# Node-tile work on TensorE moved behind an edge tile's chain, and ScalarE's copies of the sums moved ahead of its node-tile work, in a graph layer kernel

## The chip, the cores and the metric

One core of one Trainium2 chip. The metric is the device time of one launch in microseconds (us), the median of several runs; lower is better. The profile is that of one execution, taken by the hardware profiler. Engines are called TensorE (PE in the rows, its weight loads PEld), VectorE (DVE), ScalarE (ACT), GpSimd (POOL) and SyncE (SP, which issues most DMAs).

## What is computed

A layer of a graph network over 6,250 nodes with 256 features and 106,250 edges that are sorted by their target node. Three parts are added up: graph attention, a linear-attention mixer, and a feed-forward part that only the better half of the nodes keeps. Cut to what matters:

```python
xn = layernorm(x)
# graph attention, 4 heads of 64
h = xn @ W
e = leaky_relu(a_src[src] + a_dst[dst], 0.2)
ex = exp(e - segment_max(e, dst)[dst])
gnn = sigmoid(segment_sum(ex * h[src], dst) / segment_sum(ex, dst) + bias)
# mixer: key softmax over the nodes, one context matrix per head, a gate
mix = (q @ context) * sigmoid(gelu(ln(xn) @ Wg1) @ Wg2) @ Wproj
x1 = x + gnn + mix
# feed-forward for the nodes with the highest routing weight
xn2 = layernorm(x1)
y = gelu(xn2 @ w1 + b1) @ w2 + b2
out = x1 + xn2 + selected * (y * weight)
```

## The kernel before, in words

Nodes are cut into 49 tiles of 128, edges into 52 tiles of 2,048 (16 columns of 128). A first stage (to about 190 us) normalises the nodes and makes the table `feat_d` of `h` and the source scores. The stage of this change is the last big one, from line 888 on. All five engines run the same numbered passes k = 0, 1, 2, ... In pass k the edge tile k is worked on, together with a few node tiles that lie some passes behind: `MERGE` works on node tile k-5, `SUM` on k-6, `FF1` and `GELU` on k-7, `OUT` on k-8 (lines 43 and 859 to 872). The first passes (0 to 4) also carry the mixer's context (`CONTEXT_A`, `CONTEXT_B`), which the change leaves where it was. Passes 52 to 54 have no edge tile; then comes the search for the routing threshold.

Each engine executes its own list of steps in the order in which `steps(...)` names them, pass after pass; nothing is reordered at run time. Engines meet through counting semaphores (`wait_ge`). The lists are the whole order of the work: there is no planner.

**The edge chain of pass k.** GpSimd gathers the 16 columns of source rows into `ring` (`fill`, L652), one indirect DMA for a column; `ring` has two halves, so the gather for tile k+2 may begin when the sums of tile k have read theirs. VectorE adds up the scores (`target_scores` L1107, `scores` L1118 to L1127; L1118 is the one that waits for the gathered rows, L1127 makes `lk`). TensorE turns them (`turn_scores`, L1496, into the PSUM bank `bk_t`), VectorE makes the segment maxima with two scans (`maxima`, L1135 and L1138), TensorE turns these back (`turn_maxima`, L1505), VectorE subtracts (`differences`, L1147 and L1151), ScalarE takes the exponentials (`exps`, L1353), VectorE scales the gathered rows by them (`messages`, L1164, four instructions), and TensorE adds them up in two halves (`first_sums`, `other_sums`, L1538). ScalarE copies each half out (`keep_sums`, L1372), SyncE stores it. `scores_ahead` (L1480) are small matmuls for the next tile.

**The node chain.** `project` (L1549) writes `bk_t` too; `sums` on VectorE (L1214 to L1226) reads it and ends with the variance; `inverse_root` on ScalarE (L1363 and L1365, a logarithm and an exponential, each with a load of its function table) answers; `normed` on VectorE (L1199 to L1208) waits for that and makes `xn2`; `turn_normed` (L1558) and `keep_turned` (L1393) turn it. One pass later `first_ff1` and `other_ff1` (L1566, two halves) multiply it by `w1`; `hidden` on ScalarE (L1400, a table load and eight Gelus) waits for the first half before its table load and for the second before its fifth Gelu; `ff2` (L1517) waits for all eight. `mixer` (L1459, L1467), `gates` (L1383, L1387) and `products` on VectorE (L1064) make what `project` reads in the next pass.

VectorE's list, which stays as it is, is in each pass: `target_scores`, `edge_hots`, `scores`, `outputs` (L1157), `products`, `maxima`, `differences`, `merge_weights`, `messages`, `hots_ahead` (L1071), `sums`, `merge` (L1171 to L1192), `normed`. So `normed` of one pass stands ahead of `target_scores` of the next.

Before, TensorE's and ScalarE's lists are:

```python
steps(pe, [CONTEXT_A(context), EDGES(turn_scores), FF1(first_ff1), EDGES(turn_maxima), SUM(project), FF1(other_ff1),
           EDGES(first_sums), EDGES(other_sums), AHEAD(scores_ahead), CONTEXT_B(context), FF1(ff2),
           FOLD(fold), MERGE(mixer), SUM(turn_normed), SEARCH(search)])
steps(act, [CONTEXT_A(context), EDGES(exps), MERGE(merge_exp), GELU(hidden), EDGES(keep_sums), CONTEXT_B(context),
            SUM(inverse_root), MERGE(gates), SUM(keep_turned)])
```

Of the kernel before, what the change touches and what calls it, by code (L numbers as in the profile page):

```python
# [73 lines left out]
def gps_layer(nc, x, src, dst, W, att_src, att_dst, gnn_bias, Wqkv, Wproj, bproj, ln_g, ln_b, Wg1, bg1, Wg2, bg2,  # L74
# [16 lines left out]
    with ExitStack() as ctx:  # L91
# [746 lines left out]
        def steps(eng, parts_of_body):  # L838

            loop_from = LAG_OUT + 2 + (LAG_OUT % 2)

            def body(k, u):
                for lo, hi, f in parts_of_body:
                    if lo <= (k if isinstance(k, int) else loop_from) < hi:
                        f(k - lo, (u - lo) % 2)
            for k in range(loop_from):
                body(k, k % 2)
            loop_to = NI - 2 - NI % 2  # L850
            with eng.Fori(loop_from // 2, loop_to // 2) as half:
                for u in range(2):
                    body(half * 2 + u, u)
            for k in range(loop_to, NT + LAG_FF1):
                body(k, k % 2)
# [3 lines left out]
        CONTEXT_A = lambda f: (0, 5, lambda k, u: f(2 * k + 1, u))  # L859
        CONTEXT_B = lambda f: (0, 4, lambda k, u: f(2 * k + 2, u))  # L860
# [4 lines left out]
        EDGES = lambda f: (0, NI, f)  # L865
        AHEAD = lambda f: (0, NI - 1, f)
        NODE_AHEAD = lambda f: (LAG_MERGE - 1, NT + LAG_MERGE - 1, f)
        MERGE = lambda f: (LAG_MERGE, NT + LAG_MERGE, f)
        SUM = lambda f: (LAG_SUM, NT + LAG_SUM, f)
        FF1 = lambda f: (LAG_FF1, NT - 1 + LAG_FF1, f)  # L870
        GELU = lambda f: (LAG_FF1, NT + LAG_FF1, f)
# [16 lines left out]
        with nc.Block() as block:  # L888
# [441 lines left out]
            def _(act):  # L1330
# [14 lines left out]
                def context(k, u):  # L1345
                    lo, hi = CHUNKS[k]
                    sweep(act, lo, hi, 4 if lo == 0 else 0, 1 if hi == NT else 0, context_tile, n=4)
# [47 lines left out]
                def hidden(i, u):  # L1395
                    if not known_below(i, 1):
                        act.wait_ge(S("ff2_done"), i)
                    for m in range(FT):
# [3 lines left out]

                renorm(0, 0)
                context(0, 0)
                steps(act, [CONTEXT_A(context), EDGES(exps), MERGE(merge_exp), GELU(hidden), EDGES(keep_sums), CONTEXT_B(context),
                            SUM(inverse_root), MERGE(gates), SUM(keep_turned)])

            @block.tensor
            def _(pe):
# [61 lines left out]
                def scores(k, u):  # L1471

                    pe.wait_ge(S("hotT_made"), k + 1)
                    pe.wait_ge(S(f"stat_in{u}"), 32 * (k - u) + 64)
                    if not known_below(k, 1):
                        pe.wait_ge(S("maxcol_made"), k)
                    for n in range(NB):
                        for j in range(TG):
                            q = j * GI + 2 * n
                            mm = T.matmul(bk_e[:, q * SPLIT:(q + 2) * SPLIT], hotT[:, (n * TG + j) * P:(n * TG + j + 1) * P],  # L1480
                                          stat[:, u, n, :], start=True, stop=True)
                    mm.then_inc(S("scores_done"), 1)
# [110 lines left out]
                def ties():  # L1593
# [4 lines left out]

                context(0, 0)
                scores(0, 0)  # L1600
                steps(pe, [CONTEXT_A(context), EDGES(turn_scores), FF1(first_ff1), EDGES(turn_maxima), SUM(project), FF1(other_ff1),
                           EDGES(first_sums), EDGES(other_sums), AHEAD(scores_ahead), CONTEXT_B(context), FF1(ff2),
                           FOLD(fold), MERGE(mixer), SUM(turn_normed), SEARCH(search)])


# [43 lines left out]
```

## Time and profile before

| | |
|---|---|
| median of 3 runs | 1402.17 us (1401.62 to 1403.92) |
| the profiled execution's own time | 1406.48 us |
| its span, first to last instruction | 1404.5 us |
| mean granted TensorE clock | 0.883 of full speed |
| data moved by DMA | 210.65 MB, mean 150 GB/s |

In a row of the timeline stand the start in us from the span's start, the length in us, the engine, the line, the operation, what it writes and reads, and how many instructions the row merges; in brackets the idle time of the engine ahead of it and what ended that. A merged row's length is from its first start to its last end. The execution's own time is 2 us longer than its span.

### The profile page before, as it was taken

Reading aid. Unit: us, or ns where it says so; the run is one execution under the profiler, and the core shown is the slowest. Engines: PE = TensorE matmul, PEld = TensorE weight load, DVE = VectorE, ACT = ScalarE, POOL = GpSimd, SP = SyncE. Lnnn points to the kernel's source line nnn. Section 1 sums busy time; section 2 is a strip of 40 time slices with the busy share of each in tenths; the row PEclk is TensorE's granted clock in tenths of the full one; section 3 lists DMA queues with packets and bytes.
Section 4 is the critical chain, followed back from the end, with each engine's and each line's share of the span. In section 5 each row is a group of like instructions: output and inputs, shape, how many; then the busy total and the mean of one; then the engine's idle time right before and its main releaser. Section 6 shows DMA issues by size and latency. Waiting matters only on the chain. (4 is left out here: it accounts for less than half of the span.)

```text
span 1404.5 us, 27080 instructions
## 1 busy us (share of the span) xinstructions
PE 1056.7 (75%) x6567; PEld 832.2 (59%) x6567; DVE 1081.5 (77%) x2779; ACT 561.0 (40%) x1347; POOL 847.5 (60%) x872
## 2 busy tenths in 40 slices
PE   1499845664688778788888878888988888888860
PEld 1377633443466667566676666666767666676740
DVE  7888746656787878788877877887887788878567
ACT  2244433330254444444444444444444444444630
POOL 6000047675777777777777777777777777774000
PEclk9999967786698989999998998999999899988975
DMA  9455586564555556555555555555556556554105
GB/s 272 156 190 193 180 129 175 158 161 113 147 151 150 158 147 155 153 156 143 153 158 140 154 156 146 148 159 150 150 155 159 142 156 159 152 146 111 34 0 183
DMA packets 165933, 210.65 MB, mean 150 GB/s; under 512 B 51115, under 2 KB 130539, under 8 KB 165791
## 3 DMA queue, kind: packets, MB, share of 16 engines
q0 software_dynamic: 39936, 110.81, 30.8%
q1 hardware_dynamic: 125959, 99.41, 24.6%
q8 instruction: 15, 0.25, 0.1%
q14 instruction: 23, 0.19, 0.1%
HBM read 165.80 MB, written 44.30 MB: 150 GB/s over the span
## 5 line engine op out<-in xcount | busy, mean ns | idle before, releaser
L652 POOL DMA_INDIRECT ring<-feat_d,idx x832 | 821.8, 988 | 280.4 <-issue 250.3
L1538 PE MATMUL bank<-ring,hot 128*64 128x265 f32 x1664 | 222.2, 414 | 60.5 <-DVE ring L1164 60.5
L1566 PEld LDWEIGHTS bank<-late,w_s 128*128 128x128 f32 x1568 | 242.1, 240 | 9.3 <-ACT late L1393 3.5
L1566 PE MATMUL bank<-late,w_s 128*128 128x128 f32 x1568 | 244.5, 323 | 2.8 <-ACT late L1393 2.8
L1164 DVE TENSOR_TENSOR ring<-ring,bank 128x1024 f32<-128x1024 f32 x208 | 240.0, 1217 | 1.8 <-ACT bank L1353 1.8
L1538 PEld LDWEIGHTS bank<-ring,hot 128*64 128x64 f32 x1664 | 123.7, 145 | 143.9 <-issue 70.2
L1517 PE MATMUL bank<-w_s,hT 128*128 128x256 f32 x784 | 185.9, 390 | 3.7 <-ACT hT L1400 3.7
L1517 PEld LDWEIGHTS bank<-w_s,hT 128*128 128x128 f32 x784 | 146.9, 193 | 22.7 <-ACT hT L1400 4.3
L1353 ACT ACTIVATE bank<-diff 128x64 f32<-128x64 f32 x52 | 11.8, 228 | 335.8 <-DVE diff L1151 330.7
L1496 PE MATMUL bank<-ident,lk 128*16 128x128 f32 x208 | 43.0, 346 | 121.2 <-DVE lk L1127 113.8
L1400 ACT ACTIVATE hT<-bank,b_s 128x128 f32<-128x128 f32 x392 | 107.9, 380 | 8.5 <-PE bank L1566 7.9
L1372 ACT ACTIVATE wout<-bank 128x265 f32<-128x265 f32 x104 | 40.9, 393 | 175.9 <-PE bank L1538 168.5
L1496 PEld LDWEIGHTS bank<-ident,lk 128*16 128x16 f32 x208 | 17.1, 102 | 139.4 <-issue 67.3
L1135 DVE TENSOR_TENSOR_SCAN forth<-brk,bank 16x512 f32<-16x512 f32 x52 | 62.8, 1207 | 23.8 <-PE bank L1496 22.2
L1416 PE MATMUL bank<-big,sc 128*128 (+1 forms) x196 | 53.3, 418 | 31.8 <-ACT big L1334 31.5
L661 POOL PARTITION_ALL_REDUCE late<-wout x1 | 1.1, 1082 | 109.2 <-issue 109.2
L1082 DVE TENSOR_TENSOR hot<-bank,dlocT 128x512 f32<-128x512 f32 x104 | 66.5, 681 | 0.0
L1400 ACT ACT_TABLE_LOAD x49 | 62.9, 1283 | 7.8 <-PE bank L1566 7.0
L1138 DVE TENSOR_TENSOR_SCAN srow<-brk,forth 16x512 f32<-16x512 f32 x52 | 63.2, 1215 | 1.8
L1383 ACT ACTIVATE sc<-bank,hbg 128x128 f32<-128x128 f32 x98 | 30.7, 364 | 83.7 <-PE bank L1467 83.7
L1416 PEld LDWEIGHTS bank<-big,sc 128*128 128x128 f32 x196 | 36.5, 203 | 46.5 <-ACT big L1334 25.1
L614 PE MATMUL bank<-late,sa 128*128 128x328 f32 x196 | 63.5, 447 | 0.1
(231 smaller groups left out, 1700.2 us busy)
## 6 DMA issues: line engine op xcount, KB each, us to landing
parts_d<-wout SPq DMA_DIRECT2D x208, 66.2 KB
lists<-dloc_d SPq DMA_DIRECT2D x104, 128.0 KB
ring<-feat_d,idx POOLq DMA_INDIRECT x832
parts_d<-hot SPq DMA_DIRECT2D x50, 265.0 KB, 2.6
parts<-parts_d SPq DMA_DIRECT2D x49, 265.0 KB
xs<-in_x SPq DMA_DIRECT2D x74, 128.0 KB, 3.5
feat_d<-parts SPq DMA_DIRECT2D x49, 130.0 KB, 2.5
big<-in_x SPq DMA_DIRECT2D x7, 896.0 KB, 11.1
```

Of the source, the lines that this page charges most:

```text
L614: mm = T.matmul(bank[2 + u][:, 0:WA], sa[:, u, t * P:(t + 1) * P], wa_s[:, t, :], start=(t == 0), stop=(t == CT - 1))
L652: pool.indirect_dma_start(out=ring[:, u * TI + q, 0:AW], out_offset=None, in_=feat_d, in_offset=bass.IndirectOffsetOnAxis(ap=idx[:, u, q:q ...
L1082: V.tensor_tensor(hot[:, tiles, :], iota_ps.unsqueeze(1).to_broadcast([P, 2 * TG, WIN]), dlocT[:, bass.ds(k, 1), tiles].rearrange("p a q - ...
L1135: V.tensor_tensor_scan(forth[:, :], brk[:, 0:GE], bk_t[0:TI, :], LOWEST, ALU.add, ALU.max).then_inc(S("forth_made"), 1)
L1138: V.tensor_tensor_scan(srow[:, :][:, ::-1], brk[:, 1:GE + 1][:, ::-1], forth[:, :][:, ::-1], LOWEST, ALU.add, ALU.max).then_inc(S("max_mad ...
L1164: V.tensor_tensor(feats, feats, ex[:, g * TG:(g + 1) * TG, :].unsqueeze(3) .to_broadcast([P, TG, HEADS, HD]), ALU.mult).then_inc(S("scaled ...
L1400: A.activation(hT[:, m, :], bank[6 + m // 4][:, (m % 4) * P:(m % 4 + 1) * P], ACT.Gelu_apprx_tanh, bias=b1_s[:, m:m + 1]).then_inc(S("gelu ...
L1416: mm = T.matmul(bk_c[t][:, 0:C], sc[:, u, t * P:(t + 1) * P], big[:, bass.ds(i, 1), :].rearrange("p a c -> p (a c)"), start=s, stop=e)
L1496: mm = T.transpose(bk_t[0:TI, :].rearrange("r (e j) -> r j e", j=TG)[:, j, :], lk[:, u, j, :], ident[:, :])
L1517: mm = T.matmul(bk_o[:, 0:C], hT[:, m, :], w2_s[:, m, :], start=(m == 0), stop=(m == FT - 1))
L1538: mm = T.matmul(bank[2 + n][c * WIN:(c + 1) * WIN, 0:SW], hot[:, q, :], ring[:, u * TI + q, 0:SW], start=(j == 0), stop=(j == TG - 1))
L1566: mm = T.matmul(bank[6 + m // 4][:, (m % 4) * P:(m % 4 + 1) * P], w1_s[:, t, m * P:(m + 1) * P], xn2T[:, t * P:(t + 1) * P], start=(t == 0 ...
```

## The change

In TensorE's list `turn_maxima`, `first_sums`, `other_sums` and `scores_ahead` follow `turn_scores` directly; `project`, `first_ff1` and `other_ff1` come behind them, ahead of `ff2`. In ScalarE's list `keep_sums` comes directly behind `exps`, then `merge_exp`, and `hidden` stands directly ahead of `inverse_root`. No instruction, wait, buffer or DMA is added or taken away.

```diff
-                steps(act, [CONTEXT_A(context), EDGES(exps), MERGE(merge_exp), GELU(hidden), EDGES(keep_sums), CONTEXT_B(context),
+                steps(act, [CONTEXT_A(context), EDGES(exps), EDGES(keep_sums), MERGE(merge_exp), CONTEXT_B(context), GELU(hidden),
                             SUM(inverse_root), MERGE(gates), SUM(keep_turned)])
...
-                steps(pe, [CONTEXT_A(context), EDGES(turn_scores), FF1(first_ff1), EDGES(turn_maxima), SUM(project), FF1(other_ff1),
-                           EDGES(first_sums), EDGES(other_sums), AHEAD(scores_ahead), CONTEXT_B(context), FF1(ff2),
+                steps(pe, [CONTEXT_A(context), EDGES(turn_scores), EDGES(turn_maxima), EDGES(first_sums), EDGES(other_sums),
+                           AHEAD(scores_ahead), CONTEXT_B(context), SUM(project), FF1(first_ff1), FF1(other_ff1), FF1(ff2),
                            FOLD(fold), MERGE(mixer), SUM(turn_normed), SEARCH(search)])
```

## Rows read from the trace of the kernel before

**Rows 1.** Page: busy us of each engine, its share, its instructions.

```profile
PE 1056.7 (75%) x6567; PEld 832.2 (59%) x6567; DVE 1081.5 (77%) x2779; ACT 561.0 (40%) x1347; POOL 847.5 (60%) x872
```

**Rows 2.** Page, costliest groups: the gathers; busy, mean ns of one, idle before.

```profile
L652 POOL DMA_INDIRECT ring<-feat_d,idx x832 | 821.8, 988 | 280.4 <-issue 250.3
```

**Rows 3.** List of waits: us in total, times, longest us.

```profile
DVE ring L1147 <- PE bank L1505: 55.8, 52, 1.5
...
DVE idx L1118 <- DMA ring<-feat_d,idx: 31.9, 32, 2.6
...
POOL ring L652 <- PE bank L1538: 29.8, 37, 9.9
```

**Rows 4.** Timeline, GpSimd: first gathers of tiles 19 and 20, sixteen rows apart.

```profile
603.53 1.15 POOL L652 DMA_INDIRECT ring<-feat_d,idx  x1 [0.30 <-issue]
...
624.18 0.94 POOL L652 DMA_INDIRECT ring<-feat_d,idx  x1 [0.30 <-issue]
```

**Rows 5.** Timeline, 1288 us: the last edge tile's leaky scores.

```profile
1287.83 0.22 DVE L1127 SCALAR_TENSOR_TENSOR lk<-lk 128x64 f32<-128x64 f32 x1
```

**Rows 6.** Timeline, 370 to 381 us: passes 6 and 7 on VectorE and ScalarE.

```profile
370.37 0.42 DVE L1214 TENSOR_TENSOR sd<-bank,prow 128x256 f32<-128x256 f32 x1
...
374.19 1.28 ACT L1363 ACT_TABLE_LOAD   x1
...
377.33 0.43 DVE L1199 TENSOR_SCALAR late<-sd,bn 128x256 f32<-128x256 f32 x1 [2.23 <-ACT bn L1365]
...
380.48 0.23 DVE L1127 SCALAR_TENSOR_TENSOR lk<-lk 128x64 f32<-128x64 f32 x1
```

**Rows 7.** Timeline, 626 to 643 us: pass 19.

```profile
626.43 0.23 DVE L1127 SCALAR_TENSOR_TENSOR lk<-lk 128x64 f32<-128x64 f32 x1
...
630.66 1.13 PE L1549 MATMUL bank<-wproj_s,sc 128*128 128x256 f32 x4
...
631.62 1.95 PE L1566 MATMUL bank<-late,w_s 128*128 128x128 f32 x16
...
633.45 2.18 ACT L1400 ACTIVATE hT<-bank,b_s 128x128 f32<-128x128 f32 x8
...
634.23 2.01 PE L1538 MATMUL bank<-ring,hot 128*64 128x265 f32 x16 [0.66 <-DVE ring L1164]
...
636.50 2.01 PE L1538 MATMUL bank<-ring,hot 128*64 128x265 f32 x16 [0.25 <-DVE ring L1164]
...
638.65 3.70 PE L1517 MATMUL bank<-w_s,hT 128*128 128x256 f32 x16
```

**Rows 8.** Timeline, TensorE: sums of passes 5 and 6, first half in pass 7.

```profile
349.99 6.31 PE L1538 MATMUL bank<-ring,hot 128*64 128x265 f32 x32 [3.61 <-DVE ring L1164]
...
367.79 5.95 PE L1538 MATMUL bank<-ring,hot 128*64 128x265 f32 x32 [3.13 <-DVE ring L1164]
...
381.57 3.62 PE L1566 MATMUL bank<-late,w_s 128*128 128x128 f32 x16
```

**Rows 9.** Stretches: us, PE, PEld, DVE, ACT, POOL busy, granted clock, DMA, GB/s.

```profile
350.00:354.50 4.50, 4.50 (x22) 2.75 (x24) 4.29 (x11) 0.39 (x1) 1.06 (x2) 0.50 0.25 68
...
634.20:638.50 4.30, 4.01 (x34) 2.18 (x35) 4.20 (x7) 1.82 (x7) 3.33 (x4) 1.00 0.40 117
```

**Rows 10.** Timeline, 1320 to 1333 us: pass 53, which has no edge tile.

```profile
1320.65 2.05 PE L1566 MATMUL bank<-late,w_s 128*128 128x128 f32 x16 [0.93 <-ACT late L1393]
...
1322.78 1.28 ACT L1400 ACT_TABLE_LOAD   x1 [1.38 <-PE bank L1566]
...
1324.08 1.14 ACT L1400 ACTIVATE hT<-bank,b_s 128x128 f32<-128x128 f32 x4
...
1326.59 3.72 PE L1517 MATMUL bank<-w_s,hT 128*128 128x256 f32 x16 [1.24 <-ACT hT L1400]
...
1332.53 0.42 DVE L1064 SCALAR_TENSOR_TENSOR sc<-sc,bank 128x256 f32<-128x256 f32 x1 [1.16 <-ACT sc L1383]
```

**Rows 11.** Timeline, pass 6 on VectorE: where nothing stands ahead of the turned maxima.

```profile
362.70 0.23 DVE L1147 TENSOR_TENSOR ring<-bank,lastT 128x64 f32<-128x64 f32 x1 [0.81 <-PE bank L1505]
```

## The prediction, made before the changed kernel ran

> **What bounds the kernel now.** I read the page first, then the list of waits, then the timeline of one pass. By busy shares VectorE leads with 77%, TensorE has 75%, GpSimd only 60% [rows 1]. GpSimd's share misleads: its 832 gathers are busy for 821.8 us and stand 250.3 us in gaps that the profile puts down to issuing [rows 2], so together they fill 1,072 us, and of other waits GpSimd has only 29.8 us, for TensorE's sums [rows 3]. The timeline shows the beat: the gathers of tile 19 start at 603.53, those of tile 20 at 624.18, 20.65 us for sixteen, each with the same 0.30 us ahead of it [rows 4]. From pass 7 to pass 51 the leaky scores come every (1287.83 - 380.48) / 44 = 20.62 us [rows 5, 6]. So in these passes GpSimd's gathers set the beat, and VectorE, the next engine, reaches the gathered rows a little early: it waits for them in 32 passes, 31.9 us in all [rows 3]. What the reader is to see: the present lists of TensorE and ScalarE fit into the gathers' beat with about a microsecond to spare.
>
> **What the change does, step by step.** No instruction is added, so no busy time changes and no function table is loaded more often; only the order in which the steps can run does. I follow one pass from L1127 of one tile to L1127 of the next, because VectorE's list has `normed` ahead of the next tile's scores and so closes the ring.
>
> Step 1, from L1127 to the first sum: 634.23 - 626.43 = 7.80 us in pass 19 [rows 7]. There both halves of `ff1` had been through before the edge chain wanted TensorE (the 0.66 us ahead of the sums end with VectorE), so this is also the new order's figure. What the change can win lies here: L1147's wait for the turned maxima is 55.8 us in 52 passes [rows 3], and 0.81 us each is left where no node work stands ahead [rows 11]: 55.8 - 52 x 0.81 = 13.7 us in all.
>
> Step 2, the sums: 638.51 - 634.23 = 4.28 us at the full granted clock in pass 19 (end of the second half, 636.50 + 2.01) [rows 7, 9]. In passes 5 and 6 nothing but transposes (and in pass 6 four `project` matmuls) stands on TensorE in the 8 us or so ahead of the sums, as in the new order; there they take 6.31 and 5.95 us, and the granted clock is 0.50, the 1.2 GHz level, for their first 4.5 us [rows 8, 9]. In the new order TensorE has only transposes between the end of `turn_normed` and the sums, every pass. I take the mean of the two, 6.13, nearer in kind, and keep 4.28 and 6.31 as ends. The Trainium skill (TensorE: Matmul & The Clock Gate, Loop structure matters more than you think) says that a loop that waits long between its bursts of matmuls runs them at the low clock. It speaks against a change that gathers TensorE's idle time into one long stretch; with the opposite outcome the sum would go by 4.28.
>
> Step 3, `project` and the first half of `ff1`, now behind the sums: the next matmul followed the sums by 638.65 - 638.51 = 0.14 us with the small L1480 in between; `ff1` starts 631.62 - 630.66 = 0.96 us after `project`, and a half takes 1.95 us [rows 7]. First half done 3.05 us after the sums.
>
> Step 4, the Gelus. ScalarE's table load waits for that half: in pass 53 it comes 1322.78 - (1320.65 + 2.05) = 0.08 us behind it, and the Gelus 1.30 us later [rows 10]; eight take 2.18 us [rows 7], and the second half is done before the fifth needs it. Done 3.05 + 0.08 + 1.30 + 2.18 = 6.61 us after the sums. Before, these Gelus ran while VectorE scaled the messages and TensorE made the first sums (633.45 to 635.63 [rows 7]) and cost the ring nothing. That cover is gone: `hidden` still stands ahead of `inverse_root` in ScalarE's list, but its input now comes behind the sums, and a list is worked in order. This is the added wait. Behind it on ScalarE are queued `inverse_root`, `gates` and `keep_turned`; VectorE's `normed` waits for the first, and behind `normed` the whole next edge tile. The Trainium skill (ScalarE: Activation LUTs, What ACT_TABLE_LOAD costs) adds a drain of about 1.38 us to each change of tables; by that the three changes on this road would make the estimate 4.1 us a pass longer. The rows do not bear it out: 1.30 us from the load's start to the first Gelu.
>
> Step 5, the root: from its first table load to L1199 377.33 - 374.19 = 3.14 us [rows 6], so L1199 comes 9.75 us after the sums. VectorE's own way is shorter: L1214 can start about 1.4 us after the sums and its five instructions and `merge` are through before that.
>
> Step 6, `normed` and the next tile's scores: 380.48 - 377.33 = 3.15 us, a stretch with no wait for gathers [rows 6]. L1127 of the next tile comes 12.90 us after the sums.
>
> The new pass: 7.80 + 6.13 + 12.90 = 26.83 us, 6.21 more than 20.62. The gathers need 20.65 and fit; their wait on VectorE goes. SyncE's stores follow the copies of the sums, which waited for TensorE and not for ScalarE's list, and its loads for the next pass have more room. `keep_sums` itself is worth nothing: its cover is that wait. TensorE's own rest (`ff2`, `mixer`, gates) ends in time: from `ff2`'s start to `products` of the next pass 1332.53 - 1326.59 = 5.94 us [rows 10], so 12.55 us after the sums, against 12.90 + 0.5 when VectorE gets there.
>
> The sum: passes 7 to 51 are 45 x 6.21 = 279.5 us. Pass 6 has `project` but no Gelus: L1214 moves from 370.37 to about 375.1 (sums end at 373.74 [rows 8]), which gives 0 to 4.7; I take 2.4. In passes 52 to 54 `ff1` waits for `project` first, 0 to 0.96 each; I take 1.5 in all. Together 283 us. The profiled execution took 1406.5, so 1689.9; the median of the runs lies 4.3 us below it, so on the median 1402.2 + 283.4 = **1685.6 us**, and that is the forecast.
>
> **The rivals.**
> A: TensorE keeps the full clock in the sums. Then the pass is 7.80 + 4.28 + 12.90 = 24.98, 45 x 4.36 = 196 us, and with the 3.9 of the edges 1402 + 200 = 1602. For it: transposes and the burst of node work may hold the clock up; against it: passes 5 and 6 [rows 8, 9].
> B: the low clock lasts longer, through `project` and `ff1`. In pass 7 a half took 3.62 instead of 1.95 [rows 8]; 1.67 for the first half, 0.96 x 0.86 = 0.82 for the start of it, and 1.2 by which the second half then ends behind the fourth Gelu make 3.7 us a pass, and 1686 + 45 x 3.7 = 1852. Against it: in pass 5 the clock was back before the sums ended, since they then end within 6.31 us instead of the 8.6 that twice 4.28 would make.
> C, the other side: VectorE is the bound that counts, L1147 loses its wait behind `ff1`, and node work still fits under the gathers. It is worth up to the 13.7 us of step 1: 1388 us. The page's shares speak for it; so does the Trainium skill (Perfetto Trace Analysis, Identifying the Most-Contended Engine), by which the engine with the highest occupancy is improved first, here VectorE. It decides if the way from the sums to the next L1127 is at most 20.62 - 7.80 - 4.28 = 8.54 us; I count 12.90, and the Gelus' place ahead of the root in the list is plain. If the gathers bound as well, the time stays 1402.
>
> **How the numbers follow.** Forecast 0.75, A 0.12, B 0.09, C 0.04 (0.02 faster, 0.02 the same). The forecast's own ends are 45 x (6.31 - 6.13) = 8 us up, and down as far as the clock comes back earlier in part of the passes: halfway to A, 1644. The range of 8 in 10 covers this case whole, most of A's side (down to 1615) and a fifth of the way to B (1720). Slower by over 0.2% (3 us, about what a measurement of this kernel can tell from no change) has 0.96, faster 0.02, between 0.02.
>
> **What would show it.** In the changed kernel's trace: leaky scores (L1127) every 25 to 27 us; gathers with a pause once a tile, put down to the sums, and L1118 without its wait for them; L1199 waiting several us for the root in every pass; ScalarE's table load at L1400 released by TensorE's `ff1`, about 3 us behind the sums, and L1363 directly behind the last Gelu; the clock at 0.50 when the sums start. The prediction is wrong if L1127 still comes every 20 to 21 us, if L1363 runs ahead of the Gelus, or if L1199's wait ends with something other than the root.

## The result: slower by 19%, and the profile after

The changed kernel took 1674.89 us in the median of ten runs (1673.63 to 1676.81), the kernel before 1401.97 beside it; the ratio is 1.1949, interval 1.1932 to 1.1967. The forecast was 1685.6. The profiled execution took 1674.46 us, its span is 1672.6, the mean granted clock 0.823.

The gathers' line of the page's costliest groups and then the list of waits, as in [rows 2, 3]:

```profile
L652 POOL DMA_INDIRECT ring<-feat_d,idx x832 | 822.7, 989 | 522.6 <-issue 373.1
```

```profile
DVE sd L1214 <- PE bank L1549: 222.6, 49, 5.5
...
POOL ring L652 <- PE bank L1538: 149.5, 30, 9.8
...
DVE late L1199 <- ACT bn L1365: 128.4, 39, 6.4
...
DVE ring L1147 <- PE bank L1505: 46.0, 52, 0.9
...
ACT L1400 <- PE bank L1566: 20.8, 8, 3.4
...
DVE idx L1118 <- DMA ring<-feat_d,idx: 0.7, 1, 0.7
```

In the list of waits of the kernel before, the first two of VectorE's waits here were shorter:

```profile
DVE late L1199 <- ACT bn L1365: 48.3, 49, 4.0
...
DVE sd L1214 <- PE bank L1549: 6.5, 3, 3.1
```

The gathers are as busy as before (822.7 against 821.8 us), but idle 522.6 us instead of 280.4: they now wait for TensorE's sums, 149.5 us against 29.8 [rows 3], and the idle time that the profile puts down to issuing grew from 250.3 us [rows 2] to 373.1. VectorE's wait for gathered rows fell from 31.9 us [rows 3] to 0.7. What the change was to win is there, L1147's wait fell from 55.8 to 46.0 us, and what it costs stands above it: VectorE waits 222.6 us for `project`, which now stands behind the sums, and 128.4 us for the root.

The timeline of pass 22 of the changed kernel, with the next L1127 as its last row; it answers to [rows 7]:

```profile
780.47 0.23 DVE L1127 SCALAR_TENSOR_TENSOR lk<-lk 128x64 f32<-128x64 f32 x1
...
788.44 6.59 PE L1538 MATMUL bank<-ring,hot 128*64 128x265 f32 x32 [3.59 <-DVE ring L1164]
...
795.18 1.11 PE L1549 MATMUL bank<-wproj_s,sc 128*128 128x256 f32 x4
...
795.72 1.28 ACT L1400 ACT_TABLE_LOAD   x1
...
796.13 3.73 PE L1566 MATMUL bank<-late,w_s 128*128 128x128 f32 x32
796.33 0.42 DVE L1214 TENSOR_TENSOR sd<-bank,prow 128x256 f32<-128x256 f32 x1 [5.38 <-PE bank L1549]
...
798.11 1.14 ACT L1400 ACTIVATE hT<-bank,b_s 128x128 f32<-128x128 f32 x4 [1.10 <-PE bank L1566]
...
799.90 1.14 ACT L1400 ACTIVATE hT<-bank,b_s 128x128 f32<-128x128 f32 x4 [0.64 <-PE bank L1566]
...
801.06 1.28 ACT L1363 ACT_TABLE_LOAD   x1
...
804.20 0.41 DVE L1199 TENSOR_SCALAR late<-sd,bn 128x256 f32<-128x256 f32 x1 [3.06 <-issue]
...
807.33 0.23 DVE L1127 SCALAR_TENSOR_TENSOR lk<-lk 128x64 f32<-128x64 f32 x1
```

Read it from row to row: 7.97 us from L1127 to the sums, 6.59 for the sums (to 795.03), then `project`, both halves of `ff1` in one stretch, four Gelus released by the first half and four by the second, the root's first table load directly behind the last Gelu, L1199 at 9.17 us after the sums, L1127 3.13 us later. The pass takes 26.86 us. From pass 7 (382.38) to pass 51 (1546.54) the mean is 26.46 us; before it was 20.62 [rows 5, 6]. These 44 passes alone account for 1164.2 - 907.4 = 256.8 of the 268.1 us by which the span grew; 1.9 us had arisen by L1127 of pass 7, and 9.4 come behind L1127 of pass 51.

(The profile puts L1199's 3.06 us here down to issuing; in 39 passes it names the root, L1365, as in the list above.)

GpSimd a pass earlier: the last gather for tile 22 and the first for tile 23, which waits 5.83 us for the sums of tile 21. The third row is the first gather for tile 24.

```profile
759.30 0.95 POOL L652 DMA_INDIRECT ring<-feat_d,idx  x1 [0.30 <-issue]
766.08 0.94 POOL L652 DMA_INDIRECT ring<-feat_d,idx  x1 [5.83 <-PE bank L1538]
...
793.26 0.94 POOL L652 DMA_INDIRECT ring<-feat_d,idx  x1 [7.18 <-issue]
```

From 421 to 1507 us there are 42 such pauses of 5.4 to 7.2 us, one a tile; the profile puts part of them down to issuing, as in the third row. Before, the next tile's gathers followed 0.30 us behind [rows 4].

The sums of passes 23, 24 and 25, and two stretches with the granted clock in the third column from the end, as [rows 8, 9]:

```profile
815.15 5.20 PE L1538 MATMUL bank<-ring,hot 128*64 128x265 f32 x32 [3.51 <-DVE ring L1164]
...
841.08 5.88 PE L1538 MATMUL bank<-ring,hot 128*64 128x265 f32 x32 [3.60 <-DVE ring L1164]
...
867.07 6.54 PE L1538 MATMUL bank<-ring,hot 128*64 128x265 f32 x32 [3.50 <-DVE ring L1164]
```

```profile
788.40:795.00 6.60, 6.56 (x33) 3.52 (x34) 2.55 (x3) 0.39 (x1) 1.44 (x2) 0.57 0.06 12
780.00:788.40 8.40, 1.23 (x8) 0.83 (x8) 7.14 (x18) 0.75 (x4) 4.86 (x5) 0.73 0.47 134
```

In the 8.4 us ahead of the sums TensorE is busy 1.23 us, all transposes; in the sums the mean granted clock is 0.57, so most of them run at the 1.2 GHz level (0.50). The four sums shown, 6.59 us of pass 22 among them, have a mean of 6.05 us; passes 7 to 50 have the same mean.

### The profile page after: what moved, and what is told of

Read it like the earlier page. It is cut to its first block and busy times, and to the rows that moved or that the text cites. A ratio compares the mean times of both kernels' runs of the same rounds, so it can differ in the third digit from the quotient of the medians.

```text
span 1672.6 us, 27080 instructions
## 1 busy us (share of the span) xinstructions
PE 1086.3 (65%) x6567; PEld 816.1 (49%) x6567; DVE 1078.0 (64%) x2779; ACT 559.3 (33%) x1347; POOL 848.5 (51%) x872
## 5 line engine op out<-in xcount | busy, mean ns | idle before, releaser
L652 POOL DMA_INDIRECT ring<-feat_d,idx x832 | 822.7, 989 | 522.6 <-issue 373.1
L1538 PE MATMUL bank<-ring,hot 128*64 128x265 f32 x1664 | 313.2, 555 | 183.9 <-DVE ring L1164 183.9
L1538 PEld LDWEIGHTS bank<-ring,hot 128*64 128x64 f32 x1664 | 171.2, 201 | 307.0 <-issue 217.2
L1566 PEld LDWEIGHTS bank<-late,w_s 128*128 128x128 f32 x1568 | 182.8, 192 | 2.5
L1566 PE MATMUL bank<-late,w_s 128*128 128x128 f32 x1568 | 183.3, 275 | 0.0
L1214 DVE TENSOR_TENSOR sd<-bank,prow 128x256 f32<-128x256 f32 x49 | 20.8, 425 | 222.6 <-PE bank L1549 222.6
L1400 ACT ACTIVATE hT<-bank,b_s 128x128 f32<-128x128 f32 x392 | 111.3, 371 | 72.3 <-PE bank L1566 72.2
L1505 PE MATMUL bank<-ident,srow 16*128 16x16 f32 x208 | 32.7, 273 | 143.4 <-DVE srow L1138 143.4
L1199 DVE TENSOR_SCALAR late<-sd,bn 128x256 f32<-128x256 f32 x49 | 20.4, 416 | 156.0 <-ACT bn L1365 128.4
L1505 PEld LDWEIGHTS bank<-ident,srow 16*128 16x128 f32 x208 | 28.7, 208 | 157.6 <-issue 157.6
L1353 ACT ACTIVATE bank<-diff 128x64 f32<-128x64 f32 x52 | 11.8, 228 | 254.7 <-DVE diff L1151 253.5
L1496 PE MATMUL bank<-ident,lk 128*16 128x128 f32 x208 | 32.8, 282 | 63.6 <-DVE lk L1127 63.6
L1135 DVE TENSOR_TENSOR_SCAN forth<-brk,bank 16x512 f32<-16x512 f32 x52 | 62.8, 1207 | 13.9 <-PE bank L1496 13.7
```

The lines of the kernel that those rows point to most:

```text
L652: pool.indirect_dma_start(out=ring[:, u * TI + q, 0:AW], out_offset=None, in_=feat_d, in_offset=bass.IndirectOffsetOnAxis(ap=idx[:, u, q:q ...
L1135: V.tensor_tensor_scan(forth[:, :], brk[:, 0:GE], bk_t[0:TI, :], LOWEST, ALU.add, ALU.max).then_inc(S("forth_made"), 1)
L1400: A.activation(hT[:, m, :], bank[6 + m // 4][:, (m % 4) * P:(m % 4 + 1) * P], ACT.Gelu_apprx_tanh, bias=b1_s[:, m:m + 1]).then_inc(S("gelu ...
L1505: mm = T.transpose(bk_e[:, MCOL + j * TI:MCOL + (j + 1) * TI], srow[:, :].rearrange("r (e j) -> r j e", j=TG)[:, j, :], ident[0:TI, 0:TI])
L1538: mm = T.matmul(bank[2 + n][c * WIN:(c + 1) * WIN, 0:SW], hot[:, q, :], ring[:, u * TI + q, 0:SW], start=(j == 0), stop=(j == TG - 1))
L1566: mm = T.matmul(bank[6 + m // 4][:, (m % 4) * P:(m % 4 + 1) * P], w1_s[:, t, m * P:(m + 1) * P], xn2T[:, t * P:(t + 1) * P], start=(t == 0 ...
```

## The experiments

The theory: once the way from the sums through `project`, `ff1`, the Gelus, the root and `normed` to the next L1127 no longer fits under the gathers, that closed chain, the ring of the prediction, sets the pass, 45 times. The rivals: that GpSimd or VectorE's own load bound either kernel, that one moved step is all of it, that the long sums have nothing to do with the clock, that the loss sits in the place of the Gelus alone. Ratios are against the kernel before, on the same chip.

**`project` alone behind the sums**, in the kernel before.

```diff
-steps(pe, [..., EDGES(turn_maxima), SUM(project), FF1(other_ff1), EDGES(first_sums), EDGES(other_sums), AHEAD(scores_ahead), CONTEXT_B(context), FF1(ff2),
+steps(pe, [..., EDGES(turn_maxima), FF1(other_ff1), EDGES(first_sums), EDGES(other_sums), AHEAD(scores_ahead), CONTEXT_B(context), SUM(project), FF1(ff2),
```

> The kernel before with one step moved: project goes behind scores_ahead, FF1 and ScalarE's list stay. Theory (the ring from the sums through ScalarE's root to the next scores sets the pass once it is longer than the gathers): L1214 starts 1.3 us after the sums, variance 3.4, root 6.6, next L1127 9.9; with 8.2 us ahead of the sums and 4.2 for them a pass of 22.3 us, 1.7 over 20.6, so 1402 + 45 x 1.7 = 1478 us. Rival (only the Gelus behind the sums count): 1402 us.

Measured 1460.71 us, ratio 1.0422 (1.0370 to 1.0474). So `project` counts, and by less than I reckoned. Pass 21 in its timeline, sums done at 700.48:

```profile
700.63 1.11 PE L1549 MATMUL bank<-wproj_s,sc 128*128 128x256 f32 x4
...
701.08 1.28 ACT L1363 ACT_TABLE_LOAD   x1
...
703.69 0.18 DVE L1226 BATCH_NORM_AGGREGATE bn<-bn 128x2 f32<-128x6 f32 x1
...
703.90 0.29 ACT L1363 ACTIVATE bn<-bn,epsc 128x1 f32<-128x1 f32 x1 [1.54 <-DVE bn L1226]
...
706.06 0.42 DVE L1192 TENSOR_TENSOR sa<-sa,gbrow 128x256 f32<-128x256 f32 x1
...
706.41 0.41 DVE L1199 TENSOR_SCALAR late<-sd,bn 128x256 f32<-128x256 f32 x1
```

The table load runs at 701.08, ahead of the variance that the logarithm then waits 1.54 us for, so the root is ready at 705.71 while VectorE is still in `merge` to 706.48: L1199 starts without a wait. With the root free, VectorE's own work behind `project` is the ring; L1199 comes 5.93 us after the sums instead of the 6.6 that I took.

**`ff1` behind the sums, `project` put back ahead of them**, in the changed kernel.

```diff
-steps(pe, [..., EDGES(turn_maxima), EDGES(first_sums), EDGES(other_sums), AHEAD(scores_ahead), CONTEXT_B(context), SUM(project), FF1(first_ff1), FF1(other_ff1), FF1(ff2),
+steps(pe, [..., EDGES(turn_maxima), SUM(project), EDGES(first_sums), EDGES(other_sums), AHEAD(scores_ahead), CONTEXT_B(context), FF1(first_ff1), FF1(other_ff1), FF1(ff2),
```

> The changed kernel with project put back ahead of the sums; both halves of FF1 and the Gelus stay behind them. Theory: the halves are done 2.1 and 4.05 us after the sums, the eighth Gelu 5.2, L1199 8.4, next L1127 11.7; 7.9 + 6.05 + 11.7 = 25.6 us, 0.8 less than the changed kernel's 26.4, so about 1675 - 36 = 1639 us. Rival (project in front of FF1 is the larger part of the loss): below 1500 us.

Measured 1635.28 us, ratio 1.1666 (1.1609 to 1.1723). As the theory has it: `ff1` and the Gelus behind the sums carry most of the loss, and `project`, in front of `ff1`, adds the rest. The low clock is part of that loss: with `project` alone ahead of them the sums take 5.62 us here, where with `ff1` ahead of them, in the run above, they took 4.27. Pass 21, sums done at 751.70:

```profile
746.07 5.62 PE L1538 MATMUL bank<-ring,hot 128*64 128x265 f32 x32 [1.50 <-DVE ring L1164]
...
755.70 1.14 ACT L1400 ACTIVATE hT<-bank,b_s 128x128 f32<-128x128 f32 x4 [0.64 <-PE bank L1566]
...
760.00 0.41 DVE L1199 TENSOR_SCALAR late<-sd,bn 128x256 f32<-128x256 f32 x1 [4.89 <-ACT bn L1365]
```

L1199 comes 8.30 us after the sums; L1214 to L1226 were through before the sums ended, and VectorE waits 4.89 us for the root alone.

**ScalarE's list alone**, in the kernel before.

```diff
-steps(act, [CONTEXT_A(context), EDGES(exps), MERGE(merge_exp), GELU(hidden), EDGES(keep_sums), CONTEXT_B(context),
+steps(act, [CONTEXT_A(context), EDGES(exps), EDGES(keep_sums), MERGE(merge_exp), CONTEXT_B(context), GELU(hidden),
```

> The kernel before with ScalarE's new list and TensorE's old one. Theory: FF1 is ready early, but the Gelus now stand behind the copies of the sums: table load from 0.7 to 1.9 us after the sums, Gelus to 4.2, L1199 7.4, next L1127 10.7; 8.3 + 4.2 + 10.7 = 23.2 us, so 1402 + 45 x 2.6 = 1517 us. Rival (TensorE's order is all of it): 1402 us.

Measured 1556.01 us, ratio 1.1101 (1.1047 to 1.1156). The direction is the theory's, and 39 us are missing from its sum (2 of them an error of arithmetic: 1402 + 45 x 2.6 is 1519). From passes 24 and 25 of its timeline, the clock of a stretch in it, and a line of its list of waits:

```profile
802.11 6.23 PE L1517 MATMUL bank<-w_s,hT 128*128 128x256 f32 x16 [3.91 <-ACT hT L1400]
...
810.57 0.42 DVE L1064 SCALAR_TENSOR_TENSOR sc<-sc,bank 128x256 f32<-128x256 f32 x1 [1.64 <-ACT sc L1383]
```

```profile
802.10:808.30 6.20, 6.19 (x18) 5.07 (x19) 3.05 (x11) 3.04 (x4) 4.68 (x6) 0.59 0.62 158
```

```profile
DVE sc L1064 <- ACT sc L1383: 59.8, 47, 1.8
```

TensorE waits 3.91 us for the Gelus, and `ff2` then takes 6.23 us instead of 3.70 [rows 7] at a mean granted clock of 0.59. The gates come later by that, and `products`, which stands ahead of the scans on VectorE, waits 1.64 us for them in the next pass, and 59.8 us in all. The expectation had priced `ff2` at the full clock.

**TensorE's list alone**: the changed kernel with ScalarE's old list.

```diff
-steps(act, [CONTEXT_A(context), EDGES(exps), EDGES(keep_sums), MERGE(merge_exp), CONTEXT_B(context), GELU(hidden),
+steps(act, [CONTEXT_A(context), EDGES(exps), MERGE(merge_exp), GELU(hidden), EDGES(keep_sums), CONTEXT_B(context),
```

> The kernel before with TensorE's new list and ScalarE's old one, in which the copies of the sums stand behind the Gelus. Theory: Gelus done 6.0 us after the sums as in the changed kernel, then two copies of 0.39 ahead of the root, so L1199 about 9.9 instead of 9.2 and a pass 0.7 longer: 1675 + 32 = 1707 us. Rival (ScalarE's list is the cause, TensorE's alone is hidden under the gathers): 1402 us.

Measured 1713.65 us, ratio 1.2228 (1.2165 to 1.2291). TensorE's list is enough for the whole loss. With it, ScalarE's new list is the better one, by 39 us. Most of that is the two copies that otherwise stand between the Gelus and the root (in passes 20 to 29 L1199 comes 9.73 us after the sums here, 9.17 in the changed kernel); the sums are also longer, 6.30 us in the mean of passes 7 to 50 instead of 6.05, and why is not shown.

```profile
785.35 0.69 ACT L1372 ACTIVATE wout<-bank 128x265 f32<-128x265 f32 x2
...
786.06 1.28 ACT L1363 ACT_TABLE_LOAD   x1
```

The two parts of the change don't add up: 1556 - 1402 and 1714 - 1402 would make 466 us, and together they cost 273. Either list alone puts the Gelus behind the sums.

**The clock held up.** In the changed kernel, eleven products a pass whose results nobody reads fill TensorE's idle time ahead of the sums.

```diff
-steps(pe, [..., EDGES(turn_scores), EDGES(turn_maxima), EDGES(first_sums),
+steps(pe, [..., EDGES(turn_scores), FF1(spin(5)), EDGES(turn_maxima), FF1(spin(6)), EDGES(first_sums),
...
+for _ in range(n):
+    T.matmul(bank[2][:, 272:512], ident[:, :], w2_s[:, 0, 0:240], start=True, stop=True)
```

> The changed kernel with eleven extra 128x240 products a pass on TensorE, five behind turn_scores and six behind turn_maxima, into columns of a PSUM bank that nobody reads; they fill idle time ahead of the sums and change no result. Theory (the sums take 6.05 us instead of 4.28 because TensorE comes out of a long idle stretch at the 1.2 GHz level): granted clock 1.00 in the sums, sums 4.3 us, pass 24.6 instead of 26.4, 1675 - 45 x 1.8 = 1594 us. Rival (the sums are longer for another reason, as their reads or VectorE's messages): sums 6 us as before, 1675 us or more.

Measured 1597.66 us, ratio 1.1381 (1.1338 to 1.1424). Stretches of pass 21, columns as [rows 9]:

```profile
735.90:740.20 4.30, 4.04 (x35) 2.20 (x36) 2.62 (x3) 0.39 (x1) 0.95 (x2) 1.00 0.11 32
728.10:735.90 7.80, 5.88 (x30) 4.86 (x30) 6.56 (x14) 0.68 (x3) 5.28 (x6) 1.00 0.49 136
```

TensorE is busy 5.88 of the 7.8 us ahead of the sums instead of 1.23 of 8.4, the clock is 1.00, and the sums take 4.3 us. Adding work made the kernel some 77 us faster. Nothing else in the ring moved: in the means of passes 7 to 50 the sums start 7.89 us after L1127 in both kernels, and L1199 comes 9.20 us after the sums instead of 9.21. So the low clock is the cause of the longer sums. The rest of the loss, 1597.66 - 1404.98 = 192.7 us against the kernel before on this chip, is there at the full clock too; this is the time of rival A, made by hand.

**One more gather a tile**, into a buffer that nobody reads, in the kernel before and in the changed one.

```diff
+if g == 0:
...
+    pool.indirect_dma_start(out=spare[:, :], out_offset=None, in_=feat_d,
+                            in_offset=bass.IndirectOffsetOnAxis(ap=idx[:, u, 0:1], axis=0)
+                            ).then_inc(S("gen_rows"), 16)
```

> The kernel before with one more gather a tile on GpSimd (a copy of the first column's, into a tile that nobody reads). Theory (GpSimd's gathers set the beat before): 1.25 to 1.29 us more in each of passes 7 to 51, 1402 + 45 x 1.29 = 1460 us, up to 1467 with the earlier passes. Rival (VectorE's chain sets it and the gathers hide): within 5 us of 1402.

> The changed kernel with the same additional gather a tile. Theory (the gathers no longer set the beat, they have some 5 us to spare in each pass): 1675 us, within 5. Rival (the gathers still bound): 1733 us.

Measured 1467.97 us before (ratio 1.0445, 1.0404 to 1.0486) and 1677.34 us after (1.1940, 1.1896 to 1.1984, against 1.1949 without it). So the gathers set the beat before the change and not behind it. The lists of waits, first of the kernel before with the additional gather, then of the changed one (their lines stand nine lower from the gather on, L1127 is L1118 and L1547 is L1538; L653 is L652):

```profile
DVE idx L1127 <- DMA ring<-feat_d,idx: 74.6, 39, 3.8
```

```profile
POOL ring L653 <- PE bank L1547: 216.8, 47, 8.0
```

In the first VectorE waits for gathered rows 74.6 us instead of 31.9 [rows 3]; in the second the gathers still wait for the sums.

**The root ahead of the Gelus**, in the changed kernel.

```diff
-steps(act, [..., CONTEXT_B(context), GELU(hidden), SUM(inverse_root), MERGE(gates), SUM(keep_turned)])
+steps(act, [..., CONTEXT_B(context), SUM(inverse_root), GELU(hidden), MERGE(gates), SUM(keep_turned)])
```

> The changed kernel with inverse_root ahead of hidden in ScalarE's list. Rival (the Gelus' place ahead of the root is the whole loss, the rest fits): L1199 6.6 us after the sums, next L1127 9.9, pass 23.9, 1675 - 45 x 2.6 = 1558 us. Theory (the loss moves: Gelus end 10.1 us after the sums, ff2 and mixer behind them on TensorE, so the gates come at 16.1 and products, which stand ahead of the scans in VectorE's list, wait some 5.7 us for them): pass 29.5 us, 1675 + 45 x 3.1 = 1815 us.

Measured 1876.21 us, ratio 1.3364 (1.3314 to 1.3413): the loss moves and grows, by 60 us more than the theory's sum. From passes 24 and 25 of its timeline:

```profile
926.41 5.40 PE L1517 MATMUL bank<-w_s,hT 128*128 128x256 f32 x16 [4.04 <-ACT hT L1400]
926.69 0.23 DVE L1127 SCALAR_TENSOR_TENSOR lk<-lk 128x64 f32<-128x64 f32 x1
...
931.96 0.42 DVE L1157 TENSOR_TENSOR big<-bank,b2row 128x256 f32 x1 [5.04 <-PE bank L1517]
...
934.04 0.42 DVE L1064 SCALAR_TENSOR_TENSOR sc<-sc,bank 128x256 f32<-128x256 f32 x1 [1.65 <-ACT sc L1383]
...
938.16 1.28 ACT L1353 ACT_TABLE_LOAD   x1 [3.58 <-DVE diff L1151]
```

The leaky scores come early, as the rival has it. Then VectorE waits 5.04 us for `ff2` (`outputs` stands ahead of `products`, which the expectation had left out) and 1.65 more for the gates. `ff2` runs 5.40 us, again behind an idle TensorE and at a mean granted clock of 0.68, and the exponentials now need a table load on the edge chain, since the Gelus' table is the last that was loaded: L1353 has 44 loads here and none in the changed kernel. With all of `ff1`, the Gelus and `ff2` behind the sums, one of them ends late in both of ScalarE's orders.

## Where the prediction was right, and the step that was wrong

**What bounds the kernel** before: the gathers, as argued; the additional gather shows it in both kernels.

**Step 1** (7.80 us): 7.97 in pass 22 and 7.82 in pass 23 (815.15 - 807.33). The wait that goes is worth 55.8 - 46.0 = 9.8 us in all, of the 13.7 that I allowed. The edge chain did become shorter by more than that: in the mean of passes 7 to 50 this step took 8.52 us before and takes 7.89 now. Before, the gathers' beat hid those 0.6 us.

**Step 2** (6.13 us): 6.05 in the mean of the four passes shown. The low clock as its cause is shown by the run with extra products: 4.3 us at a clock of 1.00. The end of 6.31 was too low; 6.59 occurs.

**Step 3** (first half 3.05 us after the sums): 798.11 - 795.03 = 3.08 to the first Gelu.

**Step 4 failed.** "ScalarE's table load waits for that half" was read from pass 53, which is written out; in the passes of the loop the load runs at 795.72 in pass 22, right behind `merge_exp`, and only the Gelu waits. The sign that I named, a load released by `ff1` about 3 us behind the sums, is there in 8 passes alone (L1400's line in the list of waits): 8, 9 and those from 50 on, all written out. In pass 8 the step comes out as forecast:

```profile
416.53 6.52 PE L1538 MATMUL bank<-ring,hot 128*64 128x265 f32 x32 [3.61 <-DVE ring L1164]
...
426.17 1.28 ACT L1400 ACT_TABLE_LOAD   x1 [2.60 <-PE bank L1566]
...
427.47 2.18 ACT L1400 ACTIVATE hT<-bank,b_s 128x128 f32<-128x128 f32 x8
...
432.80 0.41 DVE L1199 TENSOR_SCALAR late<-sd,bn 128x256 f32<-128x256 f32 x1 [3.72 <-ACT bn L1365]
```

The sums end at 423.05, the Gelus 6.60 us and L1199 9.75 us behind them; I had 6.61 and 9.75. So it is the load's wait alone that step 4 had wrong. In pass 22, with the load out of the way, the second half of `ff1` is what the last four Gelus wait for (0.64 us), which I had as done in time. The Gelus end 799.90 + 1.14 - 795.03 = 6.01 us after the sums instead of 6.61. In the 41 passes whose load runs ahead (7 and 10 to 49) that is some 25 us less. The experiment with `project` alone missed by the same reading, on the root's load.

The drain of about 1.38 us at each change of tables, which the Trainium skill gives (ScalarE: Activation LUTs, What ACT_TABLE_LOAD costs), shows in no row here either: from the root's load at 801.06 to L1199 at 804.20 are 3.14 us, with two loads of 1.28 in them.

**Step 5** (3.14 us): 804.20 - 801.06 = 3.14.

**Step 6** (3.15 us): 3.13 in pass 22, but 3.51 in pass 21, whose L1199 starts at 776.96. That took back part of step 4's error.

**The sum:** 26.83 us a pass against 26.46, 45 x 0.37 = 17 us; on the profiled execution 1689.9 against 1674.5. In the means of passes 7 to 50 step 1 took 7.89 us (0.09 more than forecast), the sums 6.05 (0.08 less), the way from them to L1199 9.21 (0.54 less), step 6 3.31 (0.16 more). The measured time lies closer to the forecast than step 4 alone would allow, because steps 1 and 6 erred the other way; that is luck. At the edges, L1127 of pass 7 comes 1.9 us later (382.38 - 380.48), near the 2.4 allowed for pass 6, but 1.6 of that was there when pass 6 began (360.09 against 358.51), for which the forecast had no term; and the 9.4 us behind L1127 of pass 51 stand against the 6.21 + 1.5 allowed there.

**The rivals.** A did not happen by itself, but its 1602 us came out, within 5, when the clock was held up. B did not happen in the changed kernel: `ff1` takes 3.73 us for both halves in pass 22. The low clock does reach `ff2` in two of the experiments (0.59 and 0.68). C is refuted by the way from the sums to L1127, 12.30 us in pass 22, where it needed 8.54.

**What stays open:** what decides whether a table load runs ahead of its activation's wait. The loop does not divide the cases: pass 7 is written out, and its load ran at 396.96, done 1.25 us ahead of the Gelu; and with the root first, L1353's load waited 3.58 us in a pass of the loop (938.16, above). In the traces, the first Gelu waits for two things, `ff1` and the `ff2` before it (in pass 7 for `ff1` alone, and that wait sits on the Gelu). Where the load waited, as in pass 8, the wait for `ff1` is an instruction of its own ahead of the load; where it ran ahead, as in pass 22, that wait sits on the Gelu. Why the two waits are laid out differently no run shows. None of these orders beats the kernel before, whose beat is GpSimd's.

## What to carry to other kernels

A step that is moved off one engine's critical stretch is not gone: follow what it feeds, through each engine's list in order, until it meets the next pass; here `ff1`'s Gelus stood ahead of the root that the next edge tile needs. Work of another tile between the links of a dependent chain is not in its way as long as it ends before the next link is ready: it used idle time and held TensorE's clock up (1.00 in the sums of pass 19 before [rows 9], 0.57 in those of pass 22 now). Where a beat is set by an engine with a modest busy share, look at its gaps before the shares.

## What was unexpected of the hardware

A table load of ScalarE that runs ahead of what its activation waits for: 795.72 in the changed kernel, done 1.10 us before its Gelu could start, and 701.08 with `project` alone. The passes do not take the same time: the four shown have sums of 6.59, 5.20, 5.88 and 6.54 us for the same 32 matmuls. And work that only keeps TensorE busy was worth its price in idle time, 1597.66 against 1674.89 us. That agrees with the Trainium skill's picture of a loop that waits between its bursts and runs them at the low clock (TensorE: Matmul & The Clock Gate, Loop structure matters more than you think): 0.57 in the sums behind an idle stretch, 1.00 behind a filled one.
